# Summing softmax exponents on TensorE instead of GpSimd in the last stage of a four-stage image kernel

## The chip, the cores and the metric

The kernel runs on one core of a Trainium2 chip. The metric is device time of the whole program in microseconds (us), the median of several runs. The core's engines are TensorE (PE in the profile, with PEld for its weight loads), VectorE (DVE), ScalarE (ACT), GpSimd (POOL) and the DMA queue that SyncE feeds (SP, SPq). They run side by side and wait for each other on semaphores.

## The reference

Four stages work on 16 images of 128 channels and 32 x 32 pixels: self attention with 8 heads, a whitening and colouring transform, a gated transformer block with group norms, and a last self attention. The last stage, on all 16 images, with N = 1024 pixels each:

```python
def _L3_conv_ref(x, Wq, bq, Wk, bk, Wv, bv, gamma):
    xf = x.reshape(B, C, N)
    q = jnp.einsum('oc,bcn->bno', Wq, xf) + bq            # 16 channels
    k = jnp.einsum('oc,bcn->bon', Wk, xf) + bk[None, :, None]
    v = jnp.einsum('oc,bcn->bon', Wv, xf) + bv[None, :, None]
    energy = jnp.einsum('bno,bom->bnm', q, k)             # 1024 x 1024 per image
    attention = jax.nn.softmax(energy, axis=-1)
    out = jnp.einsum('bcm,bnm->bcn', v, attention).reshape(B, C, H, W)
    return gamma[0] * out + x
```

The softmax needs, for each of the 1024 queries, the sum of its 1024 exponents. The change is in how this sum is made.

## The kernel before

The stages before the last are not touched. The function `closing` is the last one. It also holds the end of the stage before: the last linear layer (w23), the final group norm and the residual, which make its input z.

Everything is pipelined over the 16 batches. `closing_steps` gives each step of each batch a time on one axis, 8 units per batch, and sorts; every engine goes through this one list and picks out its own steps, so an engine's instructions stand in this order and it never overtakes. Steps of up to five batches lie within one period of 8 units. The steps of a batch, with their lines:

- load, silu, w23 (L1674, L1747), stats and group and factors (the group norm: the helper lines L1139 to L1169 on VectorE, L1677 on TensorE, L1625 on GpSimd, the bias h + b on ScalarE in L1753), z (L1837 on VectorE);
- reach, bound, ratio, scales (L1843, L1845 on VectorE, L1680 on TensorE, L1851 to L1861): a bound by which queries and keys are scaled;
- qk (L1683, L1761), split (L1638 and L1640 on GpSimd: queries and keys as two float16 parts each), stack (twelve DMAs, L1590);
- pair (L1697, L1877): eight times, TensorE makes the energies of 128 queries against all keys and VectorE takes the row maxima; lowest (L1882) and turn (L1702 on TensorE, L1887 and L1889 on VectorE, four DMAs in L1595) put the maxima as two more rows into the queries' stack;
- score (L1709): eight per batch, numbered (half, kp) with half the half of the queries and kp a pair of key blocks; two matmuls give energy minus maximum, with keys on the partitions, and ScalarE takes the exponent (L1771) into one of eight buffers e of 128 x 2 x 512;
- pv, the value product (L1722): two matmuls of the values with such a buffer, summed over kp in one bank; it comes two scores later. After kp = 3 of a half ScalarE copies the bank out (evac, L1776);
- esum (L1649, L1652): GpSimd adds the four buffers of a half, three additions of 128 x 1024; dsum (L1729): four matmuls with a matrix of ones sum the two halves' results over the partitions, VectorE copies the two rows out (L1895), one DMA (sums, L1600) brings them to 128 partitions x 8, VectorE takes the reciprocal (L1900), and two DMAs (L1605, L1610) spread it over all partitions by way of memory (wide);
- norm (L1656 on GpSimd: output times reciprocal), zb (ScalarE, z plus the value bias), final (L1906, y = both added, on VectorE), store.

A TensorE matmul of float32 leaves two records in the trace. Two resources tie the engines. The pair of slots `mr` is shared by group, bound, v, pair, turn and dsum in turn: TensorE may write the slot of number n when VectorE is through with number n - 2. The three banks `st` are shared by w23, qk and score, and ScalarE frees them. A buffer e is written again a batch later, when its value product and its esum are through. The periods of most batches bring along w23, the group norm, z and the pairs of later batches; in the last periods this work runs out.

Of the kernel before, what the change touches and what calls it, by code (L numbers as in the profile page):

```python
# [15 lines left out]
P = 128  # L16
# [3 lines left out]
KC = N // P  # L20
# [1412 lines left out]
def closing_steps():  # L1433


    at = []
    add = lambda time, *step: at.append((time, len(at), step))
    SCORE, VALUES, PIECE, MAXIMA = 0.05, 0.2, 0.5, 0.8
    for b in range(NB):
        start = 8 * b  # L1440
        add(start - 34, "load", b)
        add(start - 31, "silu", b)
        for half in range(2):
            add(start - 29 + half + PIECE, "w23", b, half)
            add(start - 18 + half + PIECE, "qk", b, half)
            add(start - 5 + half + PIECE, "v", b, half)
        add(start - 27.1, "stats", b)
        add(start - 26 + PIECE + 0.01, "group", b)
        add(start - 24.9, "factors", b)
        add(start - 23.8, "z", b)  # L1450
        add(start - 23, "reach", b)
        add(start - 22 + PIECE + 0.01, "bound", b)
        add(start - 21.4, "ratio", b)
        add(start - 20.0, "scales", b)
        add(start - 16.4, "split", b)
        add(start - 14.5, "stack", b)
        for qc in range(KC):
            add(start - 11 + qc + MAXIMA, "pair", b, qc)
        add(start - 3.01, "lowest", b)
        add(start - 3 + MAXIMA + 0.05, "turn", b)  # L1460
        for i in range(8):
            add(start + i + SCORE, "score", b, i // 4, i % 4)
            add(start + i + 2 + VALUES, "pv", b, i // 4, i % 4)
            if i % 4:
                add(start + i + 0.3, "esum", b, i // 4, i % 4)
        for half in range(2):
            add(start + 4 * half + 6, "evac", b, half)
        add(start + 10 + PIECE, "dsum", b)
        add(start + 11, "sums", b)
        add(start + 12.3, "recip", b)  # L1470
        add(start + 12.4, "invstore", b)
        add(start + 13.3, "wide", b)
        add(start + 14.9, "norm", b)
        add(start + 15.0, "zb", b)
        add(start + 16.1, "final", b)
        add(start + 16.2, "store", b)
    return [step for _, _, step in sorted(at)]
# [27 lines left out]
def closing(nc, M, V, shared, half_b1, w23, b23, ff_in, h_in, out, scratch, nx):  # L1505
# [8 lines left out]
    esum_n = numbered(steps, esum=1)  # L1514
    with ExitStack() as ctx:
# [23 lines left out]
        esum = [sb(f"esum{half}", [P, 2, 512]) for half in range(2)]  # L1539
        mx, negm = pair("mx", [P, KC, 2]), pair("negm", [P, P])  # L1540
        top, low = sb("top", [KC, P], F16), sb("low", [KC, P], F16)
        dsum, sums_t, inverse = sb("dsum", [64, 512]), pair("sums", [P, KC]), pair("inverse", [P, KC])
# [12 lines left out]
        pv_done, evacuated, esum_done = sem("pv_done"), sem("evacuated"), sem("esum_done")  # L1555
# [9 lines left out]
        added = lambda b, half, kp: esum_n["esum", b, half, max(kp, 1)]  # L1565
# [3 lines left out]
        def _(sp):  # L1569
            for step in steps:  # L1570
# [25 lines left out]
                if kind == "sums":  # L1596
                    sp.wait_ge(mr_free, mr_n["dsum", b])
                    if b > 1:
                        sp.wait_ge(inverse_ready, b - 1)
                    sp.dma_start(sums_t[p][:, :], dsum[0:64:32, :]).then_inc(sums_in, 16)  # L1600
# [17 lines left out]
        def _(pool):  # L1618
            pool.wait_ge(weighed, 4)
            for step in steps:  # L1620
# [20 lines left out]
                if kind == "esum":  # L1641
                    half, kp = step[2:]
                    q = block_of(b, half, kp)
                    dst, src = flat(esum[half][:, :, :]), flat(e[q % 8][:, :, :])
                    pool.wait_ge(st_free, score_n(b, half, kp))
                    if kp == 1:
                        if b:
                            pool.wait_ge(mr_full, mr_n["dsum", b - 1])
                        nc.gpsimd.tensor_tensor(dst, flat(e[(q - 1) % 8][:, :, :]), src, ALU.add).then_inc(esum_done, 1)  # L1649
                    else:  # L1650
                        pool.wait_ge(esum_done, esum_n[step] - 1)
                        nc.gpsimd.tensor_tensor(dst, dst, src, ALU.add).then_inc(esum_done, 1)  # L1652
# [6 lines left out]
        def _(pe):  # L1659
            for step in steps:  # L1660
# [64 lines left out]
                if kind == "dsum":  # L1725
                    pe.wait_ge(esum_done, esum_n["esum", b, 1, 3])
                    for c in range(2):
                        for half in range(2):
                            mm = nc.tensor.matmul(slot[32 * half:32 * half + 32, 0, :], ones[:, 0:32], esum[half][:, c, :], start=(c == 0), stop=(c == 1),  # L1729
                                                  skip_group_check=True, tile_position=(0, 32 * half))  # L1730
                    mm.then_inc(mr_full, 1)

        @block.scalar
        def _(act):
            for step in steps:
# [27 lines left out]
                if kind == "score":  # L1763
                    half, kp = step[2:]
                    n, q = st_n[step], block_of(b, half, kp)
                    if b:
                        act.wait_ge(pv_done, pv_n["pv", b - 1, half, kp])
                        act.wait_ge(esum_done, added(b - 1, half, kp))
# [15 lines left out]
        def _(dve):  # L1784
# [21 lines left out]
            for step in steps:  # L1806
# [84 lines left out]
                if kind == "dsum":  # L1891
                    if b:
                        dve.wait_ge(sums_in, 16 * b)
                    dve.wait_ge(mr_full, n)
                    nc.vector.tensor_copy(dsum[:, :], slot[0:64, 0, :]).then_inc(mr_free, 1)  # L1895
                if kind == "recip":
                    if b > 1:
                        dve.wait_ge(inverse_stored, 16 * (b - 1))
                    dve.wait_ge(sums_in, 16 * (b + 1))
                    nc.vector.reciprocal(inverse[p][:, :], sums_t[p][:, :]).then_inc(inverse_ready, 1)  # L1900
# [205 lines left out]
```

## Time and profile before

| | |
|---|---|
| time, median of 3 runs | 4620.9 us (4616.62 to 4621.9) |
| profiled execution | 4619.14 us, its span 4617.3 us |
| busy in the span | PE 4120.4 us (89%), DVE 3599.5 (78%), ACT 3115.0 (67%), POOL 1517.2 (33%) |
| mean granted TensorE clock | 0.957 of full speed |
| POOL L1649 and L1652, the additions of the last stage | 32 x 2357 ns and 64 x 2353 ns |
| PE L1729, the sum over partitions | 128 records, 598 ns mean |
| PE L1722, the value products | 512 records, 661 ns mean |
| DVE L1877, the row maxima | 128 x 1219 ns |

The last stage is at work from some 4010 us to the end. Times of rows are microseconds from the span's start. A timeline row gives an instruction's (or some like ones') start, length, engine, line, operation, what it writes and reads, and in brackets how long its engine had been idle before and what ended that. A matmul's end is modelled, so what counts between matmuls is the distance of their starts. A windows row gives a stretch, its length, and how long each engine was busy in it.

### The profile page before, as it was taken

The page shows a single profiled execution, that of the slowest core. Times are in us where ns is not written, and L with a number is a line of the kernel's source. Part 1 is how long each engine was busy: PE and PEld are TensorE (multiplying, and loading weights), DVE is VectorE, ACT ScalarE, POOL GpSimd, SP SyncE. Part 2 cuts the span into 40 slices and gives each one's busy share as a digit, 9 for nine tenths or more (in the row PEclk, how much of TensorE's full clock was granted, in tenths as well). Part 3 has the DMA queues.
Part 4 walks back from the last instruction along what each step waited for, and adds up shares of the span by engine and source line. Part 5 has one row for each costly group of instructions (what it writes and reads, how often), then busy time and mean ns, then how long its engine had stood idle before and what let it go on. Part 6 is the DMA issues. An engine that isn't in the chain of part 4 may idle for free. (4 is left out here: it accounts for less than half of the span.)

```text
span 4617.3 us, 68678 instructions
## 1 busy us (share of the span) xinstructions
PE 4120.4 (89%) x25550; PEld 1200.9 (26%) x25550; DVE 3599.5 (78%) x4174; ACT 3115.0 (67%) x5561; POOL 1517.2 (33%) x854
## 2 busy tenths in 40 slices
PE   4999999999996775799999999999999999678888
PEld 1222222222221732122222222222222222123333
DVE  7999999999993366787777777787777778377774
ACT  1888888888886454467777777776777777434443
POOL 1111111111110023144433344444433443246666
PEclk6999999999998988799999999999999999779999
DMA  2322322322321244112112122111122110112221
GB/s 60 53 57 60 64 56 62 63 54 62 63 50 40 78 174 151 36 40 50 32 45 50 45 45 50 38 45 42 35 50 48 43 41 18 47 59 70 71 68 56
DMA packets 144281, 261.96 MB, mean 57 GB/s; under 512 B 58192, under 2 KB 58192, under 8 KB 143824
## 3 DMA queue, kind: packets, MB, share of 16 engines
q1 hardware_dynamic: 143952, 257.61, 21.9%
q8 instruction: 201, 3.29, 0.3%
q14 instruction: 128, 1.05, 0.1%
HBM read 155.13 MB, written 85.13 MB: 52 GB/s over the span
## 5 line engine op out<-in xcount | busy, mean ns | idle before, releaser
L755 DVE TENSOR_REDUCE c_mx<-banks 128x2 f32<-128x1024 f32 x1280 | 1524.9, 1220 | 347.2 <-PE banks L516 192.3
L634 ACT ACTIVATE c_e<-banks 128x512 f32<-128x512 f32 x2560 | 1388.0, 595 | 596.2 <-PE banks L550 326.6
L755 DVE TENSOR_REDUCE a_mx<-banks 128x2 f32<-128x1024 f32 x1024 | 1208.8, 1218 | 63.5 <-PE banks L516 53.7
L634 ACT ACTIVATE a_e<-banks 128x512 f32<-128x512 f32 x2048 | 1111.0, 595 | 178.0 <-PE banks L540 155.8
L565 PE MATMUL banks<-c_e,c_vs 128*32 128x512 f32 x4096 | 546.2, 605 | 0.0
L565 PE MATMUL banks<-a_e,a_vs 128*32 128x512 f32 x4096 | 545.5, 605 | 0.2 <-ACT a_e L634 0.2
L461 POOL TENSOR_TENSOR c_esum<-c_e,c_esum 128x1024 f32<-128x1024 f32 x217 | 511.5, 2357 | 35.7 <-ACT c_e L634 11.3
L516 PE MATMUL banks<-a_stack 48*128 48x512 f16 x2048 | 390.8, 390 | 79.7 <-DMA a_stack<-k_halves 26.5
L540 PE MATMUL banks<-a_stack 50*128 50x512 f16 x2048 | 399.5, 387 | 48.7 <-ACT a_e L634 35.3
L540 PE MATMUL banks<-c_stack 50*128 50x512 f16 x2048 | 398.6, 386 | 45.4 <-ACT c_e L634 35.8
L516 PE MATMUL banks<-c_stack 48*128 48x512 f16 x2048 | 377.0, 387 | 23.5 <-DVE c_mx L755 17.0
L458 POOL TENSOR_TENSOR c_esum<-c_e,made 128x1024 f32<-128x1024 f32 x31 | 58.7, 1893 | 689.0 <-ACT c_e L634 689.0
L1722 PE MATMUL banks<-d_e,d_vd 128*128 128x512 f32 x512 | 273.6, 661 | 4.3 <-issue 3.6
L565 PE MATMUL banks<-c_e,c_vd 128*64 128x512 f32 x1024 | 275.7, 617 | 0.0
L422 POOL TENSOR_TENSOR a_parted<-a_reach,a_over 128x1 f32<-128x1 f32 x16 | 3.0, 190 | 823.0 <-DVE a_reach L737 823.0
L540 PEld LDWEIGHTS banks<-c_stack 50*128 50x128 f16 x2048 | 98.7, 93 | 583.3 <-ACT c_e L634 550.7
L540 PEld LDWEIGHTS banks<-a_stack 50*128 50x128 f16 x2048 | 99.3, 93 | 567.8 <-ACT a_e L634 544.8
L1771 ACT ACTIVATE d_e<-banks 128x512 f32<-128x512 f32 x256 | 137.7, 590 | 126.1 <-PE banks L1709 125.4
L546 PE MATMUL banks<-c_dparts 64*128 64x512 f16 x1536 | 208.3, 376 | 2.6 <-ACT c_e L634 2.5
L524 PE MATMUL banks<-c_dparts 64*128 64x512 f16 x1536 | 202.6, 376 | 1.9 <-DVE c_mx L755 1.8
L516 PEld LDWEIGHTS banks<-c_stack 48*128 48x128 f16 x2048 | 96.8, 94 | 408.0 <-DVE c_mx L755 258.0
L516 PEld LDWEIGHTS banks<-a_stack 48*128 48x128 f16 x2048 | 100.2, 94 | 332.2 <-DVE a_mx L755 238.4
(356 smaller groups left out, 4461.2 us busy)
## 6 DMA issues: line engine op xcount, KB each, us to landing
a_stack<-q_halves SPq DMA_DIRECT2D x96, 128.0 KB, 4.3
a_stack<-k_halves SPq DMA_DIRECT2D x96, 128.0 KB, 7.2
c_stack<-q_halves SPq DMA_DIRECT2D x96, 128.0 KB, 4.3
c_stack<-k_halves SPq DMA_DIRECT2D x96, 128.0 KB, 7.0
early_x<-in_x SPq DMA_DIRECT2D x16, 512.0 KB, 9.1
a_res<-in_x SPq DMA_DIRECT2D x16, 512.0 KB, 4.1
q_halves<-a_parts SPq DMA_DIRECT2D x16, 512.0 KB, 3.0
k_halves<-a_parts SPq DMA_DIRECT2D x16, 512.0 KB, 3.8
```

What stands on the lines that cost most here:

```text
L422: nc.gpsimd.tensor_tensor(parted[:, 0:n_s], reach[:, 1:1 + n_s], over[:, 0:n_w:3], ALU.mult).then_inc(ratio_step, 1)
L458: nc.gpsimd.tensor_tensor(dst, src, nought, ALU.add).then_inc(esum_done, 1)
L461: nc.gpsimd.tensor_tensor(dst, src, dst, ALU.add).then_inc(esum_done, 1)
L516: mm = nc.tensor.matmul(slot[:, h, :], stack[0][p][rows, two, queries], stack[1][p][rows, two, keys], start=True, stop=True)
L524: mm = nc.tensor.matmul(slot[:, h, :], dparts[0][p][rows, a, queries], dparts[1][p][rows, c, keys], start=(t == 0), stop=(t == 2))
L540: nc.tensor.matmul(bank_of(n - 1 + h), stack[1][p][rows, two, keys], stack[0][p][rows, two, queries], start=True, stop=True).then_inc(st_f ...
L546: nc.tensor.matmul(bank_of(n - 1 + h), dparts[1][p][rows, c, keys], dparts[0][p][rows, a, queries], start=(t == 0), stop=False)
L565: mm = nc.tensor.matmul(po[width * h:width * h + width, :], v, src[:, h, :], start=(kc == 0), stop=(kc == KC - 1), skip_group_check=True, ...
L634: nc.scalar.activation(e[q % 4][:, 2 * i + h, :], bank_of(n - 1 + h), ACT.Exp).then_inc(st_free, 1)
L755: nc.vector.tensor_reduce(mx[j % 2][:, :, i, qc, half], slot[:, :, :], AX.X, ALU.max).then_inc(mr_free, 1)
L1722: mm = nc.tensor.matmul(po, vd[p][:, kc, :], e[block_of(b, half, kp) % 8][:, c, :], start=(kc == 0), stop=(kc == KC - 1), skip_group_check ...
L1771: nc.scalar.activation(e[q % 8][:, c, :], bank_of(n - 1 + c), ACT.Exp).then_inc(st_free, 1)
```

## The change

GpSimd's steps esum go, and with them their buffers and semaphore. The step dsum is now one per half of the queries. In it TensorE takes the eight key blocks of the half straight from the buffers e: eight matmuls with 32 columns of ones, in four column groups of 32 (block kc in group kc mod 4), two after one another in each group. So a half leaves four partial sums. VectorE copies 128 x 512 of them, four DMAs in place of one bring them to the 64 partitions of this half, and a new small reduction adds the four before the reciprocal. The step stands right behind the value product of kp = 3 of its half; before, it stood one value product later, and once per batch. ScalarE waits with a buffer's next exponents for the half's dsum.

```diff
         for i in range(8):
             add(start + i + SCORE, "score", b, i // 4, i % 4)
             add(start + i + 2 + VALUES, "pv", b, i // 4, i % 4)
-            if i % 4:
-                add(start + i + 0.3, "esum", b, i // 4, i % 4)
         for half in range(2):
             add(start + 4 * half + 6, "evac", b, half)
-        add(start + 10 + PIECE, "dsum", b)
-        add(start + 11, "sums", b)
+        for half in range(2):
+            add(start + 5.3 + 4 * half, "dsum", b, half)
+            add(start + 5.8 + 4 * half, "sums", b, half)
...
                 if kind == "sums":
-                    sp.wait_ge(mr_free, mr_n["dsum", b])
+                    half = step[2]
+                    sp.wait_ge(mr_free, mr_n["dsum", b, half])
                     if b > 1:
                         sp.wait_ge(inverse_ready, b - 1)
-                    sp.dma_start(sums_t[p][:, :], dsum[0:64:32, :]).then_inc(sums_in, 16)
+                    for j in range(4):
+                        sp.dma_start(sums_t[p][64 * half:64 * half + 64, KC * j:KC * j + KC], dsum[half][32 * j:32 * j + 1, :]).then_inc(sums_in, 16)
...
-                if kind == "esum":
-                    half, kp = step[2:]
-                    q = block_of(b, half, kp)
-                    dst, src = flat(esum[half][:, :, :]), flat(e[q % 8][:, :, :])
-                    pool.wait_ge(st_free, score_n(b, half, kp))
-                    if kp == 1:
-                        if b:
-                            pool.wait_ge(mr_full, mr_n["dsum", b - 1])
-                        nc.gpsimd.tensor_tensor(dst, flat(e[(q - 1) % 8][:, :, :]), src, ALU.add).then_inc(esum_done, 1)
-                    else:
-                        pool.wait_ge(esum_done, esum_n[step] - 1)
-                        nc.gpsimd.tensor_tensor(dst, dst, src, ALU.add).then_inc(esum_done, 1)
...
                 if kind == "dsum":
-                    pe.wait_ge(esum_done, esum_n["esum", b, 1, 3])
-                    for c in range(2):
-                        for half in range(2):
-                            mm = nc.tensor.matmul(slot[32 * half:32 * half + 32, 0, :], ones[:, 0:32], esum[half][:, c, :], start=(c == 0), stop=(c == 1),
-                                                  skip_group_check=True, tile_position=(0, 32 * half))
+                    half = step[2]
+                    pe.wait_ge(st_free, score_n(b, half, 3))
+                    for kc in range(KC):
+                        j = kc % 4
+                        mm = nc.tensor.matmul(slot[32 * j:32 * j + 32, 0, :], ones[:, 0:32], e[block_of(b, half, kc // 2) % 8][:, kc % 2, :],
+                                              start=(kc < 4), stop=(kc >= 4), skip_group_check=True, tile_position=(0, 32 * j))
                     mm.then_inc(mr_full, 1)
...
                         act.wait_ge(pv_done, pv_n["pv", b - 1, half, kp])
-                        act.wait_ge(esum_done, added(b - 1, half, kp))
+                        act.wait_ge(mr_full, mr_n["dsum", b - 1, half])
...
-                        dve.wait_ge(sums_in, 16 * b)
+                        dve.wait_ge(sums_in, 128 * b - 64 + 64 * step[2])
                     dve.wait_ge(mr_full, n)
-                    nc.vector.tensor_copy(dsum[:, :], slot[0:64, 0, :]).then_inc(mr_free, 1)
+                    nc.vector.tensor_copy(dsum[step[2]][:, :], slot[:, 0, :]).then_inc(mr_free, 1)
...
-                    dve.wait_ge(sums_in, 16 * (b + 1))
-                    nc.vector.reciprocal(inverse[p][:, :], sums_t[p][:, :]).then_inc(inverse_ready, 1)
+                    dve.wait_ge(sums_in, 128 * (b + 1))
+                    nc.vector.tensor_reduce(whole[:, :], sums_t[p][:, :].rearrange("p (j c) -> p c j", j=4), AX.X, ALU.add).then_inc(summed, 1)
+                    dve.wait_ge(summed, b + 1)
+                    nc.vector.reciprocal(inverse[p][:, :], whole[:, :]).then_inc(inverse_ready, 1)
```

The order on VectorE, before, from the third row maxima of a period (d_mx) through y and z to the copy of the sum (d_dsum) and the bound (d_over):

```order
L1877 TENSOR_REDUCE d_mx<-banks 128x2
L1906 TENSOR_TENSOR d_y<-d_osb,d_zb 128x1024
L1837 SCALAR_TENSOR_TENSOR d_z<-d_fin,next_g_a,d_hb 128x1024
L1877 TENSOR_REDUCE d_mx<-banks 128x2
L1843 TENSOR_REDUCE d_xm<-d_z 128x1
L1845 SCALAR_TENSOR_TENSOR d_wr<-d_largest,d_xm,d_nothing 128x2
L1816 TENSOR_SCALAR next_dqf<-next_x,vecs_sb 128x1024
L1821 SCALAR_TENSOR_TENSOR next_dqf<-next_qkf,next_dqf 128x1024
L1877 TENSOR_REDUCE d_mx<-banks 128x2
L1895 COPY d_dsum<-banks 64x512
L1851 RECIPROCAL d_over<-banks 128x2
L1852 COPY d_reach<-banks 128x2
```

The same stretch after; lines from here on have other numbers in the changed kernel (L1864 is the row maxima, L1895 now y, L1824 z, L1882 the copy):

```order
L1864 TENSOR_REDUCE d_mx<-banks 128x2
L1895 TENSOR_TENSOR d_y<-d_osb,d_zb 128x1024
L1824 SCALAR_TENSOR_TENSOR d_z<-next_osb,next_g_a 128x1024
L1864 TENSOR_REDUCE d_mx<-banks 128x2
L1830 TENSOR_REDUCE d_xm<-d_z 128x1
L1832 SCALAR_TENSOR_TENSOR d_wr<-d_largest,d_xm,d_nothing 128x2
L1803 TENSOR_SCALAR d_u<-early_x,vecs_sb 128x1024
L1808 SCALAR_TENSOR_TENSOR d_s<-d_th,d_u 128x1024
L1882 COPY d_dsum<-banks 128x512
L1864 TENSOR_REDUCE d_mx<-banks 128x2
L1838 RECIPROCAL d_over<-banks 128x2
L1839 COPY d_reach<-banks 128x2
```

The copy moved ahead of the fifth row maxima of the period; it is that of half 1. That of half 0 has a new place, between the maxima's last reduction (d_negm) and the turn's operations (d_top):

```order
L1145 SCALAR_TENSOR_TENSOR next_g_pair<-next_g_pair 128x1
L1869 TENSOR_REDUCE d_negm<-d_mx 128x8
L1882 COPY d_dsum<-banks 128x512
L1864 TENSOR_REDUCE d_mx<-banks 128x2
L1874 TENSOR_SCALAR d_top<-banks 8x128
```

Before, these four stood there without the copy. On TensorE, before, at the end of a half 1: value product (d_e, d_vd), sum over partitions (d_esum), bound (d_wr), pair and score (both d_stack, pair first):

```order
L1697 MATMUL banks<-d_stack 128x512 x2
L1709 MATMUL banks<-d_stack 128x512 x2
L1722 MATMUL banks<-d_e,d_vd 128x512 x2
L1697 MATMUL banks<-d_stack 128x512 x2
L1709 MATMUL banks<-d_stack 128x512 x2
L1722 MATMUL banks<-d_e,d_vd 128x512 x2
L1729 MATMUL banks<-d_esum,mats_sb 32x512 x4
L1680 MATMUL banks<-d_wr,mats_sb 128x2
L1697 MATMUL banks<-d_stack 128x512 x2
```

And after (L1683 pair, L1695 score, L1708 value product, L1716 the sum, L1666 bound):

```order
L1683 MATMUL banks<-d_stack 128x512 x2
L1695 MATMUL banks<-d_stack 128x512 x2
L1708 MATMUL banks<-d_e,d_vd 128x512 x2
L1716 MATMUL banks<-d_e,mats_sb 32x512 x8
L1683 MATMUL banks<-d_stack 128x512 x2
L1695 MATMUL banks<-d_stack 128x512 x2
L1708 MATMUL banks<-d_e,d_vd 128x512 x2
L1666 MATMUL banks<-d_wr,mats_sb 128x2
L1683 MATMUL banks<-d_stack 128x512 x2
```

The sum moved ahead of one pair, one score and one value product, has eight matmuls and no longer waits for GpSimd; the next pair now uses the slot after the sum's.

## Rows read from the trace of the kernel before

**Rows 1.** Windows: stretch, length, PE, PEld, DVE, ACT, POOL busy (count), PEclk, DMA.
```profile
4139.63:4486.43 346.80, 304.21 (x1012) 111.25 (x1012) 259.79 (x361) 152.97 (x250) 230.85 (x131) 0.94 0.22 74
4518.17:4597.97 79.80, 77.26 (x257) 28.18 (x257) 34.40 (x38) 37.04 (x65) 60.35 (x27) 1.00 0.15 52
4362.00:4366.00 4.00, 4.00 (x8) 1.17 (x10) 4.00 (x3) 2.44 (x5) 3.92 (x2) 0.57 0.32 131
```
**Rows 2.** Timeline of TensorE in two periods: start, us, engine, line, operation, [idle before].
```profile
4336.86 0.39 PE L1697 MATMUL banks<-d_stack 48*128 48x512 f16 x2 [0.46 <-DVE d_dsum L1895]
...
4347.73 0.39 PE L1697 MATMUL banks<-d_stack 48*128 48x512 f16 x2
...
4349.76 0.30 PE L1702 MATMUL banks<-mats_sb,d_negm 128*128 128x128 f32 x1 [1.64 <-DVE d_negm L1882]
...
4357.00 0.39 PE L1697 MATMUL banks<-d_stack 48*128 48x512 f16 x2
...
4361.97 0.39 PE L1709 MATMUL banks<-d_stack 50*128 50x512 f16 x2 [2.13 <-ACT d_e L1771]
```
**Rows 3.** Timeline of TensorE: matmuls in four column groups, and in two.
```profile
3002.81 1.06 PE L565 MATMUL banks<-c_e,c_vs 128*32 128x512 f32 x8
...
4599.90 1.91 PE L1729 MATMUL banks<-d_esum,mats_sb 128*32 128x512 f32 x8 [1.94 <-POOL d_esum L1652]
```
**Rows 4.** Timeline of the last batch's end, DMA queue and GpSimd.
```profile
4602.63 0.55 SPq L1600 DMA_DIRECT2D d_sums<-d_dsum  x1
...
4606.35 0.32 SPq L1610 DMA_DIRECT2D d_wide<-inverse  x1
4610.07 2.34 POOL L1656 TENSOR_TENSOR d_osb<-d_osb,d_wide 128x1024 f32<-128x1024 f32 x1 [10.31 <-DMA d_wide<-inverse]
```
**Rows 5.** Timeline of VectorE, ScalarE and GpSimd in the periods of rows 2.
```profile
4337.30 1.22 DVE L1877 TENSOR_REDUCE d_mx<-banks 128x2 f32<-128x1024 f32 x1 [0.36 <-PE banks L1697]
...
4348.51 1.02 DVE L1145 SCALAR_TENSOR_TENSOR next_g_pair<-next_g_pair 128x1 f32<-128x1 f32 x1
...
4355.13 1.06 ACT L1771 ACTIVATE d_e<-banks 128x512 f32<-128x512 f32 x2
...
4359.62 1.15 ACT L1753 ACTIVATE d_hb<-next_qkf,next_g_b 128x1024 f32<-128x1024 f32 x1 [3.43 <-DVE next_g_b L1169]
...
4361.51 2.09 POOL L1638 TENSOR_TENSOR d_parts<-d_qkf,made 64x1024 f16<-64x1024 f32 x1 [2.38 <-ACT d_qkf L1761]
...
4364.61 1.21 DVE L1877 TENSOR_REDUCE d_mx<-banks 128x2 f32<-128x1024 f32 x1
...
4370.57 0.68 DVE L1895 COPY d_dsum<-banks 64x512 f32<-64x512 f32 x1 [0.31 <-PE banks L1729]
```
**Rows 6.** Timeline of a period of the other kind, VectorE, GpSimd and TensorE.
```profile
4221.14 2.96 POOL L1638 TENSOR_TENSOR d_parts<-d_qkf,made 64x1024 f16<-64x1024 f32 x1
4221.14 1.22 DVE L1906 TENSOR_TENSOR d_y<-d_osb,d_zb 128x1024 f32<-128x1024 f32 x1
4222.27 2.92 DVE L1837 SCALAR_TENSOR_TENSOR d_z<-d_fin,next_g_a,d_hb 128x1024 f32<-128x1024 f32 x1
...
4224.18 2.99 POOL L1640 TENSOR_TENSOR d_parts<-d_qkf,d_parts 64x1024 f16<-64x1024 f32 x1
...
4225.11 1.21 DVE L1877 TENSOR_REDUCE d_mx<-banks 128x2 f32<-128x1024 f32 x1
...
4230.82 0.38 PE L1680 MATMUL banks<-d_wr,mats_sb 128*128 128x2 f32 x2 [1.69 <-DVE d_mx L1877]
```
**Rows 7.** Timeline of the end of that period, DMA queue and TensorE's next first pair.
```profile
4240.90 0.32 SPq L1610 DMA_DIRECT2D d_wide<-inverse  x1
...
4243.94 0.39 PE L1697 MATMUL banks<-d_stack 48*128 48x512 f16 x2
```
**Rows 8.** Timeline of the first period, VectorE and TensorE.
```profile
4086.40 3.97 DVE L1845 SCALAR_TENSOR_TENSOR d_wr<-d_largest,d_xm,d_nothing 128x2 f32<-128x2 f32 x1
...
4095.50 0.61 PE L1697 MATMUL banks<-d_stack 48*128 48x512 f16 x2 [3.94 <-DVE d_mx L1877]
```

More of the change, by code:

```diff
@@ L1513, in closing @@
     evac_n = numbered(steps, evac=1)
-    esum_n = numbered(steps, esum=1)
     with ExitStack() as ctx:
@@ L1538, in closing @@
         e = [sb(f"e{i}", [P, 2, 512]) for i in range(8)]
-        esum = [sb(f"esum{half}", [P, 2, 512]) for half in range(2)]
         mx, negm = pair("mx", [P, KC, 2]), pair("negm", [P, P])
         top, low = sb("top", [KC, P], F16), sb("low", [KC, P], F16)
-        dsum, sums_t, inverse = sb("dsum", [64, 512]), pair("sums", [P, KC]), pair("inverse", [P, KC])
+        dsum, sums_t, whole, inverse = pair("dsum", [P, 512]), pair("sums", [P, 4 * KC]), sb("whole", [P, KC]), pair("inverse", [P, KC])
         osb, wide, zb, y = pair("osb", [P, N]), sb("wide", [P, N]), pair("zb", [P, N]), pair("y", [P, N])
@@ L1554, in closing @@
         neg_ready, top_ready, smax_ready = sem("neg_ready"), sem("top_ready"), sem("smax_ready")
-        pv_done, evacuated, esum_done = sem("pv_done"), sem("evacuated"), sem("esum_done")
+        pv_done, evacuated, summed = sem("pv_done"), sem("evacuated"), sem("summed")
         sums_in, inverse_ready, inverse_stored, wide_ready = sem("sums_in"), sem("inverse_ready"), sem("inverse_stored"), sem("wide_ready")
@@ L1564, in closing @@
         score_n = lambda b, half, kp: st_n["score", b, half, kp]
-        added = lambda b, half, kp: esum_n["esum", b, half, max(kp, 1)]
         image = lambda b: Batch(b // 2, b % 2)
```

## The prediction

> **What bounds the kernel now.** I read the page first, then the windows of the last stage, then the timeline of two of its periods, then its start and end. Only the last stage changes, some 600 of the span's 4617.3 us.
>
> It repeats one period per batch. I set a period's zero where the fourth value product (L1722) of a query half ends and the first maxima pair (L1697) of a later batch starts. Ten such periods take 346.8 us, 34.68 each [rows 1]: TensorE is busy 304.2 of them at a granted clock of 0.94, VectorE 259.8, GpSimd 230.9. TensorE is nearly full, and the reader is to see in the timeline what it waits for. In a period of the commoner kind it waits 1.64 us before the turn of the row maxima (L1702), then 2.13 us for exponents [rows 2]; behind the second the granted clock is 0.57 for 4 us [rows 1], so with levels of 1.2 and 2.4 GHz some 4 x 0.43 = 1.7 us of work are lost. The 2.13 us come from GpSimd: its additions delay the small operations of the group norm, and ScalarE waits.
>
> The other kind of period decides my forecast. There GpSimd's small operations come in time, and TensorE still waits, 1.69 us for VectorE's maxima [rows 6]. VectorE's queue is what is late: its y (L1906) and z (L1837) collide with GpSimd's split (L1638, L1640). z takes 2.92 us, and the next reduction starts 1.01 us after L1638 ends. The additions go, the split stays.
>
> **The change part by part.** *TensorE.* Before: four matmuls in two column groups, eight records, 1.91 us. After: eight matmuls in four groups per half, sixteen records. The value products of the stage before run eight records in four groups in 1.06 us [rows 3]: all four go side by side. A half's sum is then four rounds, as the old one was: 1.85 (the 1.91 less what overlaps the next matmul). The other end, two groups at a time, is 3.8; I take 1.85, the case of the nearer row. A period gets one more sum.
>
> *Half 0's sum* stands at the zero, ahead of the turn, which now waits for VectorE's copy of it. In the last batch the sums' DMA is issued 2.73 us after the sum begins, straight behind that copy [rows 3, 4]; so the turn goes at 2.75. It went at 2.03 [rows 2]: +0.7, the wait for the maxima being covered.
>
> *VectorE against the split.* From the turn on TensorE's order is as before, so the third maxima pair comes 7.24 later [rows 2], at 9.99, its reduction 0.44 behind (as with the pair of 4336.86) [rows 2, 5], at 10.43, and y 1.13 behind that (1.22 less overlap), at 11.56. ScalarE's exponents come 5.37 after the turn, at 8.12, take 1.06, then the bias (L1753) with nothing to wait for, at 9.18, and 1.89 later the split [rows 2, 5]: 11.07. So the split is half a microsecond ahead of y. L1638 holds y up until about 12.95 (1.74 of it are seen alone behind y in rows 6, 2.09 with its start in rows 5; I take 1.9). y goes, next start at 14.0; L1640, waiting by then, takes 2.0; z follows, 1.0. In rows 6 the engines take turns like this: y, L1638, z, L1640. The next reduction starts at 17.0.
>
> The Trainium skill, SBUF — State Buffer, Who interferes with whom, has it that a VectorE instruction with two SBUF inputs and a GpSimd one that reads SBUF exclude each other for a whole instruction, and the one issued first goes. By that rule the split's half microsecond decides too, with the same sum; and the trace agrees, z's 2.92 us beside 1.22 for the like-sized y [rows 6].
>
> From that reduction VectorE has the same seven operations as before, the copy of the sum now one place earlier. They took from 4364.61 to the end of the copy, 6.64 us, 0.31 of it idle [rows 5]; so TensorE's sixth pair goes at 17.0 + 6.3 + 0.05 = 23.35, and the next zero is 10.87 behind that (4336.86 to 4347.73) [rows 2]: 34.2 us. Half 1's sum is hidden: between the third pair and it TensorE has two scores, two value products and a pair, some 4.9 us (estimated from the 4.97 less 2.13 that the like steps took from the third pair to the score behind the wait [rows 2], and one more value product); it is through with the sum at about 16.8, and waits until 18.2 for the slot of the reduction that starts at 17.0. Two more gaps follow before 23.35. Gaps like these may bring the lower clock (nothing to 1.7 us); I take half, 0.85. So 35.05 against 34.68: ten periods, **+3.7**. Behind the waiting copy VectorE has the fifth reduction and the bound's two operations; TensorE's bound (L1680) waits for them.
>
> *Four DMAs for one.* SP's sums of half 1 stand behind the stack's twelve, as before, and are through 2.0 us later (three more at 0.65: 0.55 and the gap [rows 4]); the reduction and the reciprocal wait for them, and behind these the copy of the values. That costs nothing to 2.0 a period; I take nothing, since the split, which the stack follows, starts at 11.07 and no longer at 13.8 [rows 5]. Those of half 0 stand ahead of the turn's four: 4 x 0.65 = 2.6 us later. In a full period the first score that needs the turn stands behind the third pair, over 7.2 us after it [rows 2], which covers 2.6; in the last two periods fewer steps lie between, and it costs nothing to 2.6 each; I take 2.0 together.
>
> *GpSimd's 96 additions.* In the first period VectorE's L1845 is held 3.97 us behind GpSimd, and TensorE waits 3.94 for the maxima behind it [rows 8]: gone, **-4.0**. Elsewhere only the 2.13 and its clock go, which the sum above has replaced.
>
> *The end.* There TensorE is busy 77.3 of 79.8 us [rows 1], so three sums are on the path: +5.6; the late score +2.0; three more DMAs at the very end and the new reduction +2.2; the wait for GpSimd's last addition, 1.94 [rows 3], goes. **+7.9**.
>
> Sum: -4.0 + 3.7 + 7.9 = +7.6 on the profiled execution's 4619.1 us. That lies 1.8 below the median of the runs, 4620.9, inside their spread; I forecast by the median: about 4628.
>
> **The rivals.** *y first.* If the bias comes 0.5 us later than I think, or the reduction earlier, y precedes the split, and rows 6 repeat: from y to the next reduction 3.97, so 15.5 in place of 17.0, a period of 33.55 (or 32.7 to 34.4), ten times -1.1, in all -7: 4614, not slower. For it: rows 6 have the two within a rounding; against: both starts hang on the same turn.
>
> *The norm first.* GpSimd's product of output and reciprocals (L1656) collides with VectorE's L1145, which holds a queue of maxima and the turn. L1145 comes 0.78 after the zero [rows 2, 5]. The spread of the reciprocals was issued 3.04 before the zero where nothing was stretched [rows 7]; with 0.3 for the new reduction and 3.72 to the norm [rows 4] the norm comes at +0.98. Only 0.2 us decide. If the norm wins, L1145 waits 2.3, the turn goes at 4.15, and the lower clock is likelier: ten times 1.4 to 2.3, about 4647, slower.
>
> *VectorE's queue is not the end.* If y and z slip past, TensorE's own work is left: 30.4 - 1.7 + 1.85 and 0.7 for the turn, 31.3; ten times -3.4 makes 4591. Rows 6 speak against it.
>
> *The groups do not go side by side.* Each half 0's sum then takes 1.9 more, fifteen times: 4656. Rows 3 speak against it.
>
> **How the numbers follow.** The forecast's case has 0.38, with its own range 4619 to 4638 (no lower clock, or always); y first 0.22; the norm first 0.24; TensorE alone 0.12, since one slip of the chain at y frees it; no side by side 0.04. A difference under 0.2% (9.2 us) can't be told from none: 4611.7 to 4630.1. The forecast's case gives slower 0.17, same 0.19, faster 0.02; the norm and the groups give slower 0.28; y first gives same 0.11 and faster 0.11; TensorE alone faster 0.12. Together faster 0.25, same 0.30, slower 0.45. The range leaves out TensorE alone, the groups and the worst of the norm: 4602 to 4652.
>
> **What would show it.** Right: periods of 34 to 36 us; the split starting before y, with y and z both over 2 us; TensorE waiting for VectorE at the pair behind half 1's sum and at the bound; sixteen records of a sum in 1.9 us; the turn 2.7 behind the zero. Wrong: y of 1.2 us ahead of the split and periods under 34; L1145 of over 1 us; no such waits and TensorE busy above 95%.

## The result, and the profile after

The changed kernel takes 4638.0 us (median of 13 runs, 4627.5 to 4646.5) against 4620.3 of the kernel before (13 runs, 4614.9 to 4622.4): a ratio of 1.0038, 95% interval 1.0030 to 1.0046, so slower by 0.4%. Measured twice more (e5, e9 below) it was 1.0020 (1.0011 to 1.0030) and 1.0021 (1.0012 to 1.0030). The forecast was 4628. The profiled execution took 4628.6, one of the shortest of its runs.

The page's first part, and the granted clock in 40 slices:

```profile
PE 4139.6 (89%) x25934; PEld 1205.1 (26%) x25934; DVE 3579.6 (77%) x4206; ACT 3116.1 (67%) x5561; POOL 1289.4 (28%) x758
...
PEclk6999999999998987899999999999999999789999
```

GpSimd's additions are gone (POOL is busy 88 us of the ten steady periods below, and was for 231 [rows 1]), and the time did not fall. The windows after answer to [rows 1]: ten periods from turn to turn (L1688), then one with a collision, the one behind it, and an undisturbed one.

```profile
4138.74:4485.78 347.04, 304.41 (x1250) 110.04 (x1251) 252.12 (x381) 153.55 (x250) 88.37 (x71) 0.99 0.23 73
4208.75:4243.91 35.16, 30.11 (x126) 10.90 (x126) 26.77 (x39) 15.37 (x25) 9.19 (x8) 1.00 0.22 72
4243.91:4279.74 35.83, 31.76 (x126) 11.30 (x126) 24.82 (x39) 15.33 (x25) 7.94 (x7) 0.95 0.22 71
4348.10:4382.29 34.19, 30.12 (x126) 10.91 (x126) 24.82 (x39) 15.33 (x25) 8.54 (x8) 1.00 0.24 74
```

The reader is to see three lengths: 34.2; 0.97 more where VectorE is busy 1.95 us longer; and 1.65 more where the clock is 0.95 and TensorE's busy time 1.65 longer for the same work. TensorE in an undisturbed period (start, us, engine, line, operation, idle before), against [rows 2]:

```profile
4311.11 1.92 PE L1716 MATMUL banks<-d_e,mats_sb 128*32 128x512 f32 x16
4312.96 0.39 PE L1683 MATMUL banks<-d_stack 48*128 48x512 f16 x2
4313.91 0.33 PE L1688 MATMUL banks<-mats_sb,d_negm 128*128 128x128 f32 x1 [0.56 <-DVE d_dsum L1882]
...
4321.18 0.39 PE L1683 MATMUL banks<-d_stack 48*128 48x512 f16 x2
...
4326.09 1.92 PE L1716 MATMUL banks<-d_e,mats_sb 128*32 128x512 f32 x16
4329.39 0.39 PE L1683 MATMUL banks<-d_stack 48*128 48x512 f16 x2 [1.38 <-DVE d_mx L1864]
...
4333.29 0.38 PE L1666 MATMUL banks<-d_wr,mats_sb 128*128 128x2 f32 x2 [1.38 <-DVE d_dsum L1882]
4334.43 0.39 PE L1683 MATMUL banks<-d_stack 48*128 48x512 f16 x2 [0.75 <-DVE d_mx L1864]
```

A half's sum of sixteen records costs 1.85 us up to the next matmul, no more than the old sum of eight [rows 3]: the four groups go side by side. TensorE no longer waits for exponents [rows 2] but 3.5 us behind half 1's sum, all for VectorE. What holds VectorE is in the same period (to be set against [rows 5, 6]):

```profile
4321.62 1.23 DVE L1864 TENSOR_REDUCE d_mx<-banks 128x2 f32<-128x1024 f32 x1 [1.48 <-PE banks L1683]
4322.16 1.89 POOL L1636 TENSOR_TENSOR d_parts<-d_qkf,made 64x1024 f16<-64x1024 f32 x1 [3.10 <-ACT d_qkf L1748]
4322.76 2.37 DVE L1895 TENSOR_TENSOR d_y<-d_osb,d_zb 128x1024 f32<-128x1024 f32 x1
4324.12 3.00 POOL L1638 TENSOR_TENSOR d_parts<-d_qkf,d_parts 64x1024 f16<-64x1024 f32 x1
4325.05 3.15 DVE L1824 SCALAR_TENSOR_TENSOR d_z<-next_osb,next_g_a 128x1024 f32<-128x1024 f32 x1
4328.12 1.21 DVE L1864 TENSOR_REDUCE d_mx<-banks 128x2 f32<-128x1024 f32 x1
```

The split is 0.60 ahead of y, and the two engines take turns: y ends 1.08 after L1636, L1638 1.99 after y, z 1.08 after L1638. The steady period of the forecast is there to a tenth.

What the sum of the forecast did not have (it stood among the rivals) is in the place where GpSimd's product (L1642) and VectorE's L1145 come close, here in a period with the collision and in one without:

```profile
4240.80 2.36 POOL L1642 TENSOR_TENSOR d_osb<-d_osb,d_wide 128x1024 f32<-128x1024 f32 x1 [5.12 <-DMA d_wide<-inverse]
4240.91 2.26 DVE L1145 SCALAR_TENSOR_TENSOR next_g_pair<-next_g_pair 128x1 f32<-128x1 f32 x1
4243.91 0.33 PE L1688 MATMUL banks<-mats_sb,d_negm 128*128 128x128 f32 x1 [1.54 <-DVE d_dsum L1882]
...
4346.08 0.22 DVE L1145 SCALAR_TENSOR_TENSOR next_g_pair<-next_g_pair 128x1 f32<-128x1 f32 x1
4346.16 2.36 POOL L1642 TENSOR_TENSOR d_osb<-d_osb,d_wide 128x1024 f32<-128x1024 f32 x1 [5.31 <-DMA d_wide<-inverse]
```

A tenth of a microsecond decides. Ahead by 0.11, the product holds L1145 until it ends (the product at 4243.16, L1145 at 4243.17), and the turn waits 1.54 in place of 0.56; behind by 0.08 it costs nothing. The recorded starts are not quite the dividing line: in e9 a product that starts 0.04 behind L1145 (4311.89 and 4311.85) still holds it, for 2.41.

Near the end SyncE's queue and TensorE, where four DMAs of half 0's sums now stand ahead of the turn's four:

```profile
4573.43 2.39 SPq L1598 DMA_DIRECT2D d_sums<-d_dsum  x4
4575.86 0.69 SPq L1591 DMA_DIRECT2D d_stack<-d_top  x1
...
4577.99 0.64 SPq L1591 DMA_DIRECT2D d_stack<-d_low  x1
...
4579.81 0.61 PE L1695 MATMUL banks<-d_stack 50*128 50x512 f16 x2 [2.50 <-DMA d_stack<-d_low]
```

A score waits 2.50 for them, and here the clock is at its lower level behind the wait (0.61 for the usual 0.39).

### The profile page after: what moved, and what is told of

Its sections match the earlier page's. It is cut to its first block and busy times, and to the rows that moved or that the text cites. A ratio compares the mean times of both kernels' runs of the same rounds, so it can differ in the third digit from the quotient of the medians.

```text
span 4626.8 us, 69445 instructions
## 1 busy us (share of the span) xinstructions
PE 4139.6 (89%) x25934; PEld 1205.1 (26%) x25934; DVE 3579.6 (77%) x4206; ACT 3116.1 (67%) x5561; POOL 1289.4 (28%) x758
## 5 line engine op out<-in xcount | busy, mean ns | idle before, releaser
L540 PE MATMUL banks<-c_stack 50*128 50x512 f16 x2048 | 398.6, 386 | 45.4 <-ACT c_e L634 35.8
L1708 PE MATMUL banks<-d_e,d_vd 128*128 128x512 f32 x512 | 261.7, 635 | 0.0
L1864 DVE TENSOR_REDUCE d_mx<-banks 128x2 f32<-128x1024 f32 x128 | 156.2, 1220 | 47.1 <-PE banks L1683 47.1
```

The lines of the kernel that those rows point to most:

```text
L540: nc.tensor.matmul(bank_of(n - 1 + h), stack[1][p][rows, two, keys], stack[0][p][rows, two, queries], start=True, stop=True).then_inc(st_f ...
L1708: mm = nc.tensor.matmul(po, vd[p][:, kc, :], e[block_of(b, half, kp) % 8][:, c, :], start=(kc == 0), stop=(kc == KC - 1), skip_group_check ...
L1864: nc.vector.tensor_reduce(mx[p][:, qc, :], slot[:, :, :], AX.X, ALU.max).then_inc(mr_free, 1)
```

## The experiments

The code in front of the last stage is the same in all kernels, yet the first turn stands between 4073 and 4089 us in their profiles. I therefore compare, beside the times, the last stage alone, from the first turn to the end of the span, in each profile: 540.0 us before (4077.30 to 4617.30), 547.5 after.

**e5 and e9, the changed kernel again.**

> The changed kernel itself once more, on the chip of the three kernels beside it, to compare them with. If the distance between its median (4638) and its profiled execution (4628.6) comes from how often GpSimd's product is ahead of L1145, and the clock behind it, its runs lie over some 19 us again, 4627 to 4647, median 4633 to 4641, and a profiled execution near the median shows three to seven such periods. If it was the chip, the median is near 4624, as with the product held back.

> The changed kernel a third time, beside the next three. Measured so far 1.0038 and 1.0020 of the kernel before. In its profiles, periods are 34.18 where neither L1145 meets GpSimd's product nor the clock falls, 0.95 more with the first, 1.65 more with the second; of eleven, two and three had the first, three and six the second. If the mix is chance from run to run, the ratio lies between 1.0015 and 1.0040 again, with runs over 15 to 20 us.

Measured: 4629.1 (1.0020) and 4630.6 (1.0021), runs over 23 and 15 us. The last stage took 549.2 and 551.9. The collision came three and four times (L1145 of 2.2 to 2.4 us), the lower clock in five of the ten steady periods of each (for e5 my expectation of e9 says six), in one of e9 twice (37.38). So the mix differs from run to run; the median of e5 was near neither of the two that I had named. Windows of the ten steady periods and of what follows, of e5:

```profile
4137.07:4489.86 352.79, 309.28 (x1251) 111.99 (x1251) 253.90 (x381) 153.98 (x250) 88.03 (x71) 0.98 0.23 72
4489.86:4626.60 136.74, 112.84 (x466) 40.55 (x466) 57.91 (x80) 52.04 (x88) 23.51 (x14) 0.95 0.16 50
```

and of e9:

```profile
4132.78:4488.53 355.75, 310.93 (x1251) 112.17 (x1251) 256.26 (x381) 153.53 (x250) 87.63 (x71) 0.97 0.23 72
4488.53:4625.20 136.67, 112.83 (x466) 40.56 (x466) 57.90 (x80) 52.01 (x88) 23.43 (x14) 0.95 0.16 50
```

Where the lower clock begins, the three profiles of the changed kernel tell too. Ahead of the last three batches it begins 0.8 to 1.5 us behind the turn in seven of the nine periods that follow a collision, where the turn had waited 1.4 to 1.7, and never there behind a turn that had waited 0.56. Otherwise it begins 20.4 to 22.1 us behind the turn, after the waits at the pair behind half 1's sum and at the bound: in seven of the thirty steady periods. Of the first profile, behind a turn that had waited 1.54, behind one that had waited 0.56, and in the second place:

```profile
4243.91:4247.91 4.00, 4.00 (x8) 1.23 (x8) 1.54 (x3) 1.08 (x2) 0.00 (x0) 0.62 0.04 3
4313.91:4317.91 4.00, 4.00 (x13) 1.51 (x15) 1.62 (x4) 1.39 (x3) 0.68 (x1) 1.00 0.04 3
4159.00:4163.00 4.00, 3.75 (x8) 1.56 (x9) 1.55 (x4) 1.08 (x2) 0.74 (x2) 0.57 0.12 23
```

**e1 and e10, the product held back.**

```diff
                 if kind == "norm":
+                    if b + 5 < NB:
+                        pool.wait_ge(gn_step, GN_STEPS * (b + 5) + 4)
```

> The changed kernel; GpSimd's product of output and reciprocals (L1642) waits until VectorE's L1145 of the same period is through. Theory A: in some periods the product starts first, L1145 then takes 2.2 us in place of 0.22, that period is 0.98 longer and the next one 1.65 longer at a lower clock; the profiled execution had two such periods of eleven, and slower runs have more. Then no L1145 over 0.3 us is left in the steady periods, these are 34.2 throughout, and the time is 4628.6 - 2 x 2.6 = about 4623 (4619 to 4626), with the runs within 8 us of each other, where those of the changed kernel lie over 19. Theory B: the runs differ because TensorE's clock falls by itself at the kernel's gaps; then the median stays at 4634 to 4640 and the spread near 19.

> The changed kernel with GpSimd's product held until L1145 is through, on the chip of the changed kernel beside it. Theory A (the product's head start costs 0.95 in its period and makes a lower clock in the next likelier): its median is 4 to 12 us below that of the changed kernel on this chip, 4621 to 4626, and the lower clock stays in some runs. Theory B (only the clock): the same median within 3 us.

Measured: 4624.2 (11 runs; 1.0011, 1.0001 to 1.0021) and 4624.3 (11 runs; 1.0005, 0.9996 to 1.0014); on the chip of e10 the changed kernel took 4630.6 (1.0021). The longest L1145 of e10 is 0.22 us, against 2.41 of e9:

```profile
L1145 DVE SCALAR_TENSOR_TENSOR next_g_pair<-next_g_pair x16: 219/219/221, 4000.8 to 4491.5; 128x1 f32<-128x1 f32 x16
```

So the collision is worth about 6 us with the clock that it brings (the two medians on one chip; the two intervals touch). The profiles give as much: nine collisions of some 0.97 in thirty periods, and six periods at the lower clock right behind them, 1.65 each, make 6.2 us for ten periods. What is left of the loss without collisions is 3.2 us in e1 and 2.6 in e10, and the second can't be told from none. The periods were 34.18, but two or three of them 35.8 at the lower clock, and single runs still reached 4638.3 and 4633.3. Of theory B something stands: the clock also falls without a collision, and the spread did not shrink to 8 us.

**e11, the opposite: the product always first.**

```diff
     dve.wait_ge(step, at(3))
+    if held:
+        dve.wait_ge(*held)
...
-                    norm_statistics(nc, dve, g, p, fin[p], image(b), gn_step, begun)
+                    norm_statistics(nc, dve, g, p, fin[p], image(b), gn_step, begun, (norm_done, b - 4) if b > 4 else None)
```

> The opposite of the kernel beside it: VectorE's L1145 waits in every period until GpSimd's product is through, as though the product were always first; the same result. Theory A: each of some eleven periods is longer by 0.95 to 1.1, and the longer wait of TensorE at the turn (1.51 in place of 0.56) brings the lower clock to most, another 1.65: 4621 + 11 x 1.0 + 6 to 11 x 1.65 = 4642 to 4652, and the runs lie closer together than those of the changed kernel. Theory B (the product's place hardly counts): 4630 to 4638.

Measured: 4658.3 (4 runs, 4655.8 to 4664.3; 1.0081, 1.0065 to 1.0096), more than I expected. Eight of the ten steady periods take 37.05 to 37.58, two take 39.05 and 40.59 with the lower clock twice, and the timeline tells why:

```profile
4366.01 2.35 POOL L1644 TENSOR_TENSOR d_osb<-d_osb,d_wide 128x1024 f32<-128x1024 f32 x1 [5.23 <-DMA d_wide<-inverse]
4368.48 0.22 DVE L1147 SCALAR_TENSOR_TENSOR next_g_pair<-next_g_pair 128x1 f32<-128x1 f32 x1 [2.50 <-POOL d_osb L1644]
4369.44 0.33 PE L1690 MATMUL banks<-mats_sb,d_negm 128*128 128x128 f32 x1 [1.97 <-DVE d_dsum L1884]
4370.06 3.58 PE L1710 MATMUL banks<-d_e,d_vd 128*128 128x512 f32 x4
```

The turn (here L1690) waits 1.97, 1.41 more than undisturbed (2.11 at the end of the period that begins here, 1.55 more), and straight behind it four value products take 3.58 for 1.98, 1.6 more: 3.15 of the 3.2 by which this period, 37.39, is longer than 34.18. The lower clock comes behind every one of the eleven held turns.

**e3 and e4, y one place earlier, in the changed kernel and in the one before.**

```diff
-        add(start + 16.1, "final", b)
+        add(start + 15.7, "final", b)
```

> The changed kernel; VectorE's y (L1895) stands one place earlier, ahead of the third maxima reduction, where VectorE waits 1.48 us. Theory A (y and z against the split set the steady period): y takes 1.2 us ahead of the split, z starts at +11.6 where y did and takes the 2.4 that y took, the next reduction comes 3 us earlier, and of the 3.5 us that TensorE waits behind half 1's sum 2.5 to 3.5 go: periods of 30.7 to 31.7, ten to eleven of them, 4600 to 4612. Rival: z slips behind both operations of the split (4.9 us of GpSimd's), the next reduction comes 1 us earlier at most, and the time falls by 0 to 12: 4626 to 4638.

> The kernel before, with the same edit as the changed one has in the run beside it: y (L1906) one place earlier. Theory A: here the additions delay the norm's small operations and so the split, y is ahead of it in the commoner periods anyway, and only the other kind of period (35.3 us, four of ten in the profiled execution) can gain: 4612 to 4620. Rival: y's place is worth the same in both kernels, about 3 us a period, 4590 or so; then the additions were never what this kernel waited for.

Measured: the changed kernel with it takes 4585.4 (5 runs, 4584.0 to 4587.6; 0.9924, 0.9911 to 0.9938), the kernel before with it 4620.0 (11 runs; 1.0003, 0.9994 to 1.0012). Of e3, the timeline of VectorE and GpSimd:

```profile
4328.98 1.22 DVE L1895 TENSOR_TENSOR d_y<-d_osb,d_zb 128x1024 f32<-128x1024 f32 x1
4330.51 1.23 DVE L1864 TENSOR_REDUCE d_mx<-banks 128x2 f32<-128x1024 f32 x1 [0.30 <-PE banks L1683]
4331.06 1.89 POOL L1636 TENSOR_TENSOR d_parts<-d_qkf,made 64x1024 f16<-64x1024 f32 x1 [3.10 <-ACT d_qkf L1748]
4331.65 2.38 DVE L1824 SCALAR_TENSOR_TENSOR d_z<-d_fin,next_g_a,d_hb 128x1024 f32<-128x1024 f32 x1
4333.02 2.99 POOL L1638 TENSOR_TENSOR d_parts<-d_qkf,d_parts 64x1024 f16<-64x1024 f32 x1
4333.95 1.21 DVE L1864 TENSOR_REDUCE d_mx<-banks 128x2 f32<-128x1024 f32 x1
```

and the windows of its whole last stage and of one period:

```profile
4076.51:4583.60 507.09, 466.78 (x1930) 170.01 (x1930) 326.99 (x531) 232.61 (x381) 124.19 (x96) 0.97 0.23 70
4322.81:4353.93 31.12, 29.81 (x126) 10.91 (x126) 22.93 (x39) 15.46 (x25) 8.63 (x8) 1.00 0.27 82
```

z now stands where y stood and takes its 2.4; from the third reduction to the next it is 3.44 us in place of 6.50, a period takes 31.12, and not one of eleven has the lower clock. L1145 meets no product, and the runs lie within 4 us. This shows that y and z against the split set the changed kernel's period. The time is 15 us below the range that I expected, in part because the collisions and the lower clock went too: ten periods take 311.2, 31 under an undisturbed ten of the changed kernel (341.8) and 41 under the mean of its three profiles. In the kernel before, with the same edit, the timeline of a commoner period reads:

```profile
4322.10 2.35 POOL L1652 TENSOR_TENSOR d_esum<-d_esum,d_e 128x1024 f32<-128x1024 f32 x1
4322.17 2.29 DVE L1164 TENSOR_TENSOR next_g_a<-next_g_rstd,vecs_sb 128x1 f32<-128x1 f32 x1 [1.41 <-POOL next_g_rstd L1625]
...
4324.86 1.22 DVE L1906 TENSOR_TENSOR d_y<-d_osb,d_zb 128x1024 f32<-128x1024 f32 x1
...
4326.83 1.89 POOL L1638 TENSOR_TENSOR d_parts<-d_qkf,made 64x1024 f16<-64x1024 f32 x1 [2.38 <-ACT d_qkf L1761]
4327.14 2.67 DVE L1837 SCALAR_TENSOR_TENSOR d_z<-next_osb,next_g_a 128x1024 f32<-128x1024 f32 x1
```

There an addition holds L1164, 128x1, for 2.29 us; the split comes after y anyway, and only z meets it. Without the edit, in the kernel before, y is already 0.88 ahead of the split in such a period (L1638 at 4361.51 [rows 5]):

```profile
4360.64 1.22 DVE L1906 TENSOR_TENSOR d_y<-d_osb,d_zb 128x1024 f32<-128x1024 f32 x1
```

So the edit moves nothing there. In the other kind of period, which I had thought might gain, y one place earlier meets an addition instead (4218.81, 3.20 us for 1.22), and the period stays at 35.2. Only the two edits together pay.

**e6 and e7, half 1's and half 0's sum run twice.**

```diff
-                    for kc in range(KC):
+                    for kc in list(range(KC)) * (2 if half == 1 else 1):
```

(In e7 half == 0.)

> The changed kernel; the eight matmuls of half 1's sum run twice over (1.86 us more, the same result). Theory A (that sum stands in the 1.38 us that TensorE waits for the reduction behind z): a steady period grows by 0.5 at most, the last four batches by 1.86 each: 11 x 0.5 + 4 x 1.86 = 13 over the changed kernel, or less where the shorter wait keeps the clock up: 4640 to 4652. Theory B (each sum costs what it takes): 16 x 1.86 = 30, 4668.

> The changed kernel; the eight matmuls of half 0's sum run twice over. Theory A (it stands ahead of the turn, from which the rest of the period follows): every period grows by 1.86, 16 x 1.86 = 30 over the changed kernel: 4660 to 4672; the product of L1642 comes before L1145 no oftener, since both hang on the period's zero. Theory B (the turn has slack, TensorE's later waits take it up): 10 or less, 4640 to 4648.

Measured: 4636.0 (10 runs; 1.0027, 1.0017 to 1.0037) and 4663.8 (4 runs, 4661.3 to 4664.7; 1.0090, 1.0074 to 1.0105); the changed kernel on that chip 4629.1. A period of e6, with 1.65 more work on TensorE than the undisturbed one of the changed kernel:

```profile
4179.81:4213.99 34.18, 31.76 (x141) 11.42 (x141) 24.81 (x39) 15.33 (x25) 7.03 (x8) 1.00 0.24 75
```

Half 1's sum costs nothing in a steady period, 0.9 in the one before these, and 1.7 in each of the last four batches: 6.9 us by the medians, for the 13 expected. One of e7:

```profile
4291.58:4329.13 37.55, 33.48 (x141) 12.05 (x141) 24.81 (x39) 15.34 (x25) 8.72 (x7) 0.95 0.21 68
```

Half 0's costs all it takes: 34.18 + 1.72 + 1.65 of the lower clock, which here comes in every period. That the total met the expectation is partly luck, since I had left the clock out: it takes 16.5 us in the ten periods of e7, and in those of e5 clock and collisions together took 11.0. The product was first in two periods of e7, at no cost, since the turn waits for the longer sum anyway.

**e2, the turn's DMAs first; e8 and e12, on top of y early.**

```diff
-            add(start + 5.8 + 4 * half, "sums", b, half)
+            add(start + 5.9 + 4 * half, "sums", b, half)
```

> The changed kernel; only in SyncE's queue the four DMAs of half 0's sums stand behind the turn's four DMAs. Theory A: at the end these four DMAs make the turned maxima late, the score waits 2.50 us for d_low at 4579.81 and 1.01 at 4552.51, and the clock falls behind the first (value products of 3.78 and 2.75 for 1.98). All of it goes: -2.5 - 1.0 - 2.6, so 4638 - 6 = about 4632 (4628 to 4634), and the steady periods stay at 34.2. Theory B: the turn itself is late there (it follows the sum and its copy), the DMAs only add to it: under 2 us come back, 4636 or more.

Measured: 4628.6 (10 runs, 4615.4 to 4639.9; 1.0014, 1.0002 to 1.0025). By the time this can't be told from the changed kernel's 1.0020. The last turn to the end takes 49.58, against 54.29 in the first profile of the changed kernel and 51.67 in e5, where the clock stayed up; the turn before it comes 0.8 sooner. So the order of these DMAs is worth 2.9 us in the stage, and up to 5.5 with its clock.

```diff
-            add(start + 5.3 + 4 * half, "dsum", b, half)
-            add(start + 5.8 + 4 * half, "sums", b, half)
+            add(start + 6.3 + 3 * half, "dsum", b, half)
+            add(start + 6.5 + 3.3 * half, "sums", b, half)
```

> The changed kernel with y early (4585.4) and half 0's sum, its copy and its DMAs moved behind the turn, a score and four value products. Theory A: the steady period stays at 31.1 (the sum takes the same place on TensorE; the turn waits 0.5 to 0.7 for L1869 where it waited 0.56 for the copy); at the end the score no longer waits 1.01 and 2.50 for d_low, and the clock stays up: -5 to -7, 4578 to 4581. Rival: the sum needs a slot that the first reduction still holds, TensorE waits there about 1 us a period, and the time stays at 4585 or grows to 4596.

Measured: 4586.0 (5 runs; 0.9922, 0.9909 to 0.9936): no gain. The end is 3.1 shorter, but the turn waits 0.87 for L1869 on average where it waited 0.56 for the copy, and a period grows to 31.36. In the profiles the last stage is 1.7 us shorter than that of e3 (505.4 and 507.1), too little to be seen in the times. With the sum ahead, TensorE has work while VectorE gets the maxima ready.

> Two edits together: y one place earlier on VectorE (4585.4 by itself) and the turn's four DMAs ahead of those of half 0's sums in SyncE's queue (end 5.5 shorter by itself: 49.58 for 54.29 behind the last turn, 0.8 before it). They act in different places, so they add: 4585.4 - 5.5 = 4580 (4578 to 4582), runs within 5 us; 0.991 of the kernel before. If the score at the end waits for something else next, 4583 to 4586.

Measured: 4583.7 (5 runs, 4580.7 to 4592.3; 0.9919, 0.9905 to 0.9933), the fastest version, though not separable from e3 by its time. In the profile they add, with 4.7 of the 5.5 us expected: its last stage takes 502.4 against 507.1 of e3. The time lies in the second range that I had named, but not for its reason: the score at the end waits only 0.57, as in e2. The runs lie over 12 us, not 5.

```profile
4079.54:4581.90 502.36, 465.18 (x1930) 169.79 (x1930) 326.83 (x531) 230.69 (x381) 124.23 (x96) 0.97 0.24 71
```

## Why the prediction was right, point by point

The direction, the steady period and nearly each start in it were right; the first measurement lies 10 us above the number, inside the range, the later two at 8 to 9 us over the kernel before, where 7.6 were forecast. That the total came so near is in part luck: the clock behind the gaps was put too high, and a term that was left out, the collision, made up for it (below).

*The steady period.* Forecast and measured, from the start of half 0's sum at 4311.11: turn 2.75 and 2.80; third pair 9.99 and 10.07; split 11.07 and 11.05; y 11.56 and 11.65; next reduction 17.0 and 17.01; pair behind half 1's sum 18.2 and 18.28; sixth pair 23.35 and 23.32; next zero 34.2 and 34.18. The signs of being right are there: y and z of 2.37 and 3.15, the split first, waits at the pair behind half 1's sum and at the bound, sixteen records in 1.92 us, the turn at 2.80; only six of thirty periods, of 36.6 to 37.4 with two of these costs each (collision and lower clock, or the lower clock twice), lie above the 34 to 36 us named. One sign of being wrong is there too: L1145 of over 1 us, in two to four of eleven periods.

The Trainium skill, SBUF — State Buffer, Who interferes with whom, has such operations of VectorE and GpSimd exclude each other, the one issued first going first. The trace agrees in y and z against the split, and in L1145, which ends 0.01 us after the product at 4243.17; by the recorded starts the product of e9 that begins 0.04 us behind L1145 and still holds it is an exception.

*The clock.* I took half of 1.7 a period, 0.85, for the gaps. Measured, a stretch at the lower clock costs 1.65; it came twice in the ten steady periods of the first profile, five and six times in the two others, 0.7 a period on the mean. But six of these thirteen stand right behind a collision. The gaps that I had named brought seven in thirty, 0.4 a period.

*Ten periods,* forecast +3.7: +0.2, +6.0 and +9.0 in the three profiles (347.04, 352.79, 355.75 against 346.79). An undisturbed ten would be 341.8, 5.0 under the kernel before. Collisions and clock give that back: on the mean of the three, +5.1 is -5.0 undisturbed, +2.9 for the collisions, +7.2 for the clock, where the forecast had 8.5 for the clock and nothing for collisions.

*The start,* forecast -4.0: the first period fell from 33.13 to 28.30, 28.58 and 28.39, by 4.5 to 4.8.

*The end,* forecast +7.9: behind the tenth period +12.2, +7.9 and +7.8 (141.02, 136.74 and 136.67 against 128.84). Its parts were off against each other: the late scores wait 1.0 and 2.5, not 2.0 together, and the rest came to 4.3 in place of 5.9. In the first profile the lower clock behind a collision at 4482.81 (1.65) and behind the late score (54.29 against 51.67 to the end) makes the other 4.3.

*Half 1's DMAs,* forecast nothing: the reduction over their four parts stands straight behind L1848 in the steady period, no wait.

*The rivals.* "The norm first" is where the forecast was weakest. I had it as a case of its own, in all periods or in none, with 0.2 us to decide. The two starts do lie within 0.45 us of each other in the steady periods, but the spread of the reciprocals lands now earlier, now later, so the product is first in two to four of eleven periods. It costs 0.97 in its period, plus the clock, which fell behind seven of nine; held back (e10), the kernel is 6 us faster. This term was missing from the sum. In all periods it would cost more than the 4647 that I gave the rival: with L1145 held in each, a little longer than by a real collision, e11 takes 4658. "y first" is refuted as it stood: the split is ahead of y in every period of the changed kernel until the last batches. But e3, which puts y first by force, gains far more than the 1.1 a period that I gave it, since z then waits for one operation of the split in place of two: 31.12, next to the 31.3 of "TensorE alone". The groups go side by side.

What stays open: why the first 13 runs lie 0.2% higher than the two later sets (the profile of the first is one of its shortest runs, so no trace shows the others), and what makes the clock fall in one period without a collision and not in the next, with the same waits in both.

## What to carry to other kernels

Work taken off an engine uncovers what its delay had kept apart: here the additions held the split behind y in most periods, and without them it met y and z in each. Look first at who then starts at the same time; one operation moved one place was worth some 45 us, where the change alone lost 8 to 18. Where two starts lie within the scatter of a DMA, count the collision as a share of the periods, not as a case that happens or does not.

## What the runs showed that I had not expected

- The profiles of identical code ahead of the last stage differ by up to 16 us (first turn at 4073.3 to 4088.9), so one profile's span says less than the stage cut out of it.
- Waits of TensorE that add up to 4.1 us in 34 brought the lower clock (of the two levels, 2.4 and 1.2 GHz, a stretch at the lower) in two to five of ten steady periods; with 1.7 us more work in half 0's sum and the same waits in every one (e7); with waits of 2.4 in 34 in one, behind a collision (e6); with waits of 1.3 in 31 in none (e3).
- Where every period of the profile goes alike, the runs can lie close: within 4 us in e3, without the lower clock, and in the four of e7, with it in each; over 15 to 23 us in the changed kernel, where it comes and goes. It is no rule: e12, whose profile has no lower clock in its steady periods, has runs over 12 us.
